# Routers moved into the expert stages, two attentions rewritten as overlapped steps, and a low-rank branch folded into weights

### Which function is being tuned?

```python
x = x + _L0_ffn_ref(_layernorm(x), w1, w2, router_w)        # 8 experts, 256 hidden, top 2
x = x + _L1_ffn_ref(_layernorm(x), ...)                     # 8 experts + 1 shared, 512 hidden, top 2, biases
x = x + _L2_attn_ref(_layernorm(x), w_in, w_out)            # 16 heads of 8 features, causal, alibi
x = x + _L3_xattn_ref(_layernorm(x), ctx, ...)              # diagonal self-attention, cross attention, FFN
x = x + _L3_ffn_ref(_layernorm(x), fast_b, w_fc, w_proj, u, v, gate)

# L0 experts
probs = softmax(x @ router_w.T); topk_weights, selected = top_k(probs, 2)
for e in range(8):
    ew = sum(topk_weights * (selected == e)); h = x @ w1[e].T
    out = out + (h[:, I:] * silu(h[:, :I]) @ w2[e].T) * ew
# L1 experts: top-2 weights divided by their sum
out = ffn(x, shared) + sum_e ew[e] * (gelu(x @ w1[e].T + b1[e]) @ w2[e].T + b2[e])
# last part
h = bitlinear(x, w_fc) + gate * (x @ v.T @ fast_b.T @ u.T)
y = bitlinear(relu(h) ** 2, w_proj)     # bitlinear: weights rounded to -1, 0, 1 times a mean
```

### Which lines change?

The router goes into the expert stage (`routed_experts`): one expert that needs no weight yet (the shared one, or expert 7, whose output is weighted as a whole) is computed for all groups first, while VectorE runs the router. The weights are written to DRAM and read back repeated over 128 partitions by DMA, so the matmuls that spread them go. The 8-feature attention is issued as 128 steps that overlap, with separate banks for transposes, half of whose copies move to VectorE. Diagonal attention and the dense feed-forward are issued as overlapped steps with two or more buffers. In the last part the weight loads start ahead of the layer norm, the rounding overlaps the feed-forward, the low-rank product is computed once as a weight matrix and added to the rounded one, and the square moves to GpSimd. Loops of the hardware become straight code. The diff is cut to its core.

```diff
-def layer_norm(nc, name, G, src, dst, gain=None, shift=None):
+def layer_norm(nc, name, G, src, dst, gain=None, shift=None, loads=None):
...
+                landed, pairs = loads
+                for into, s in pairs:
+                    sp.dma_start(into, s).then_inc(landed, 16)
...
-def top2_weights(nc, name, G, xn, router, router_b, n_shared, normalise, combT):
...
+def routed_experts(nc, name, G, xT, xn, router, router_b, n_shared, normalise, w1, w2, n_exp, n_hidden, gated, b1, b2):
...
+    FIRST = n_exp - 1 if n_shared else 0
+    REST = [e for e in range(n_exp) if e != FIRST]
+    UNITS = [(a, FIRST, c) for a in range(NG) for c in range(HC)] + [(NG + a, e, c) for a in range(NG) for e in REST for c in range(HC)]
+    N1, N2 = NG * HC, len(REST) * HC
+    LOW = E // 2
+    EXP_AT = 1
+    EVACUATIONS = {HC * (a + 1) + 1: a for a in range(NG)}
...
+        combT = st.sb("combT", [EW, TOK])
+        wt = [st.sb(f"wt{j}", [128, E, GT]) for j in range(2)]
...
+            for a in range(NG):
+                sp.wait_ge(stored, a + 1)
+                sp.dma_start(G["comb_dram"][a, :, :], combT[0:E, columns(a)]).then_inc(written, 16)
+                sp.wait_ge(written, 16 * (a + 1))
+                if a >= 2:
+                    sp.wait_ge(hid_ready, N2 * (a - 1))
+                    if not n_shared:
+                        sp.wait_ge(weighted, a - 1)
+                for part, landed in ((slice(0, LOW), low_in), (slice(LOW, E), high_in)):
...
+            def turn(a):
+                pe.wait_ge(comb_ready, 1)
+                after(pe, stored, a)
+                for k in range(GB):
+                    m = nc.tensor.transpose(turn_ps[:, k * S:(k + 1) * S], comb[:, a * GB + k, :], G["ident"][0:S, 0:S])
+                m.then_inc(turned, 1)
...
+            def project(v):
+                a, e, c = UNITS[v]
+                j = v % 2
+                x = xn[:, columns(a)]
+                if v == 0:
+                    pe.wait_ge(loaded_first, 16 * len(first))
+                if v == N1:
+                    pe.wait_ge(loaded_rest, 16 * len(rest))
+                after(pe, act_done, v - 1)
+                m = nc.tensor.matmul(gate_ps[j][:, 0:GT], w1_sb[:, e, parts[c]], x, start=True, stop=True)
+                if gated:
+                    if v - 2 < N1:
+                        after(pe, up_copied, v - 1)
+                    else:
+                        pe.wait_ge(prod_done, v - 1 - N1)
+                    m = nc.tensor.matmul(up_ps[j][:, 0:GT], w1_sb[:, e, parts[HC + c]], x, start=True, stop=True)
+                m.then_inc(hid_in, 1)
+            def reduce(v):
+                a, e, c = UNITS[v]
+                start = v == 0 or UNITS[v - 1][0] != a
+                stop = v + 1 == len(UNITS) or UNITS[v + 1][0] != a
+                if start and 2 <= a < NG + 2:
+                    pe.wait_ge(evacuated, a - 1)
+                elif start and a >= NG + 2:
+                    pe.wait_ge(out_added, a - 1 - NG)
+                if start and a >= NG and b2 is not None:
+                    pe.wait_ge(stored, a - NG + 1)
+                    nc.tensor.matmul(out_ps[a % 2][:, 0:GT], b2_sb[:, :], combT[:, columns(a)], start=True, stop=False)
+                    start = False
+                if v < N1:
+                    pe.wait_ge(hid_first, v + 1)
+                else:
+                    pe.wait_ge(hid_ready, v + 1 - N1)
+                nc.tensor.matmul(out_ps[a % 2][:, 0:GT], w2_sb[:, e, c, :], hid[v % 3][:, :], start=start, stop=stop).then_inc(hid_used, 1)
+            pe.wait_ge(loaded, 16 * len(loads))
             for b in range(B):
-                last = nc.tensor.matmul(logit_ps[:, b * E:(b + 1) * E], xn[:, b * S:(b + 1) * S], w_sb[:, :],
-                                        start=True, stop=True)
-            last.then_inc(logits_ready, 1)
...
+            for v in range(len(UNITS)):
+                project(v)
+                if v >= 2:
+                    reduce(v - 2)
+                if v in TURNS:
+                    turn(TURNS[v])
...
+            def unit(v):
+                a, e, c = UNITS[v]
+                j = v % 2
+                u = e * HC + c
+                act.wait_ge(hid_in, v + 1)
+                if gated:
+                    if v - 2 < N1:
+                        after(act, hid_first, v - 1)
+                    else:
+                        act.wait_ge(prod_done, v - 1 - N1)
+                    nc.scalar.activation(acted[j][:, :], gate_ps[j][:, 0:GT], ACT.Silu).then_inc(act_done, 1)
+                    if v < N1:
+                        nc.scalar.activation(up[j][:, :], up_ps[j][:, 0:GT], ACT.Copy).then_inc(up_copied, 1)
+                elif v < N1:
+                    after(act, hid_used, v - 2)
+                    nc.scalar.activation(hid[v % 3][:, :], gate_ps[j][:, 0:GT], ACT.Gelu_apprx_tanh, bias=b1_sb[:, u:u + 1]).then_inc(act_done, 1)
+                    act.wait_ge(act_done, v + 1)
+                    act.sem_inc(hid_first, 1)
+                else:
+                    after(act, hid_ready, v - 1 - N1)
+                    nc.scalar.activation(acted[j][:, :], gate_ps[j][:, 0:GT], ACT.Gelu_apprx_tanh, bias=b1_sb[:, u:u + 1]).then_inc(act_done, 1)
...
+        @block.gpsimd
+        def _(pool):
+            if gated:
+                for v in range(N1):
+                    j = v % 2
+                    pool.wait_ge(up_copied, v + 1)
+                    after(pool, hid_used, v - 2)
+                    nc.gpsimd.tensor_tensor(hid[v % 3][:, :], acted[j][:, :], up[j][:, :], ALU.mult).then_inc(hid_first, 1)
+            for a in range(NG):
+                pool.wait_ge(evacuated, a + 1)
+                part = y[:, columns(a)]
+                if not n_shared:
+                    wait_weights(pool, a, FIRST)
+                    nc.gpsimd.tensor_tensor(part, part, wt[a % 2][:, FIRST, :], ALU.mult).then_inc(weighted, 1)
+                    pool.wait_ge(weighted, a + 1)
+                nc.gpsimd.tensor_tensor(xT[:, columns(a)], xT[:, columns(a)], part, ALU.add).then_inc(pool_added, 1)
...
+            def add_out(a):
+                dve.wait_ge(hid_used, N1 + (a + 1) * N2)
+                dve.wait_ge(pool_added, a + 1)
+                nc.vector.tensor_tensor(xT[:, columns(a)], xT[:, columns(a)], out_ps[a % 2][:, 0:GT], ALU.add).then_inc(out_added, 1)
+            for v in range(N1, len(UNITS)):
+                a, e, c = UNITS[v]
+                j, n = v % 2, v - N1
+                dve.wait_ge(act_done, v + 1)
+                src = acted[j]
+                if gated:
+                    after(dve, hid_ready, n - 1)
+                    nc.vector.tensor_tensor(prod[j][:, :], acted[j][:, :], up_ps[j][:, 0:GT], ALU.mult).then_inc(prod_done, 1)
+                    dve.wait_ge(prod_done, n + 1)
+                    src = prod[j]
+                if c == 0:
+                    wait_weights(dve, a, e)
+                dve.wait_ge(hid_used, v - 2)
+                nc.vector.tensor_tensor(hid[v % 3][:, :], src[:, :], wt[a % 2][:, e, :], ALU.mult).then_inc(hid_ready, 1)
+                if a > NG and n % N2 == 2:
+                    add_out(a - NG - 1)
+            add_out(NG - 1)
...
+    STEPS = 4 * B
+    FILLS = [(kind, 0) for kind in "qkv"]
+    BEHIND = {}
+    for b in range(B):
+        fill = ("qkvo"[b % GB], b // GB + (1 if b % GB < 3 else -1))
+        if 0 <= fill[1] < NG:
+            BEHIND[b] = len(FILLS)
+            FILLS.append(fill)
+    FILLS.append(("o", NG - 1))
+    NUMBER = {fill: n for n, fill in enumerate(FILLS)}
...
-        prT = st.sb("prT", [S, H, S])
+        prT = [st.sb(f"prT{j}", [S, H, S]) for j in range(2)]
...
+        fill_ps = st.ps("fill", [128, BANK])
...
+        tps = [st.ps(f"t{j}", [128, BANK]) for j in range(2)]
...
-            for b in range(B):
-                for g in range(4):
-                    turn(b, g)
-                for u in next_units(b):
-                    project(u)
-                if b + 1 < B:
-                    for g in range(4):
-                        scores(b + 1, g)
-                if b % GB == 1 and b > GB:
-                    project_out(b // GB - 1)
-                values(b)
...
+            for s in range(-5, STEPS + 3):
+                if s % 2 and s + 5 < STEPS:
+                    scores(s + 5)
+                    scores(s + 6)
+                if 0 < s <= STEPS:
+                    turn(s - 1)
+                if s % 4 == 0 and s // 4 in BEHIND:
+                    fill(BEHIND[s // 4])
+                if s % 4 == 2 and s >= 6:
+                    values((s - 6) // 4)
+            fill(NUMBER["o", NG - 1])
...
+            for s in range(STEPS + 4):
+                if s < STEPS:
+                    softmax(s)
+                if s % 2 and 2 <= s < STEPS + 2:
+                    copy_turned(s - 2)
+                if s % 4 == 3 and s >= 7:
+                    copy_z((s - 7) // 4)
...
+            for s in range(-3, STEPS + 2):
```

(167 more changed lines are left out.)

712 lines of the change are left out of this document (287 added, 425 removed).

### Where does the old version spend its time?

How to read it: one execution, slowest core, us unless ns; L and a number is a source line. 1 busy time by engine, 2 the same in 40 slices (tenths; PEclk the granted TensorE clock), 3 DMA queues, 4 the chain that set the end, 5 groups by cost and what they waited for, 6 DMA issues and landing times. The chain is left out here.

```text
span 7233.3 us, 187535 instructions
## 1 busy us (share of the span) xinstructions
PE 6303.2 (87%) x75053; PEld 3922.4 (54%) x75053; DVE 4347.9 (60%) x10220; ACT 3847.3 (53%) x9411; POOL 1414.8 (20%) x986
## 2 busy tenths in 40 slices
PE   7978999997999979999998899667878986999878
PEld 4554555555445546666666344334555653666652
DVE  5757888885446557777775333443445754666631
ACT  4755777774126636666665333564435752666631
POOL 1212111110002234343441000221021211222200
PEclk9998999997999979999999899668989997999996
DMA  0006666662000046565652000002430002787700
GB/s 24 2 12 179 166 172 172 167 164 57 0 4 9 1 130 163 155 169 149 170 150 66 30 0 0 7 1 100 172 83 26 1 3 90 238 244 242 238 15 9
DMA packets 288115, 683.56 MB, mean 95 GB/s; under 512 B 114682, under 2 KB 145912, under 8 KB 286544
## 3 DMA queue, kind: packets, MB, share of 16 engines
q1 hardware_dynamic: 284240, 663.88, 31.6%
q0 software_dynamic: 3072, 8.46, 0.5%
HBM read 413.78 MB, written 242.88 MB: 91 GB/s over the span
## 5 line engine op out<-in xcount | busy, mean ns | idle before, releaser
L996 DVE CUSTOM_DVE_ANT_0 s4x_junk<-s4x_ps_ring,s4x_maskb 100x482 f32<-100x482 f32 (+1 forms) x1536 | 929.4, 656 | 277.4 <-PE s4x_ps_ring L718 244.3
L999 DVE TENSOR_REDUCE s1x_seg_max<-s1x_ps_ring 100x1 f32<-100x482 f32 (+1 forms) x1536 | 909.6, 653 | 176.7 <-PE s1x_ps_ring L718 174.8
L882 ACT ACTIVATE s4x_p<-s4x_ps_sc 128x800 f32<-128x800 f32 x768 | 601.4, 836 | 122.1 <-PE s4x_ps_sc L771 121.0
L882 ACT ACTIVATE s1x_p<-s1x_ps_sc 128x800 f32<-128x800 f32 x768 | 599.0, 836 | 66.1 <-PE s1x_ps_sc L771 65.6
L999 DVE TENSOR_REDUCE s10x_seg_max<-s10x_ps_ring 100x1 f32<-100x482 f32 (+1 forms) x768 | 460.9, 653 | 248.0 <-PE s10x_ps_ring L718 232.5
L718 PE MATMUL s1x_ps_ring<-s1x_kst,s1x_qmax 48*100 48x482 bf16 (+1 forms) x1536 | 414.9, 402 | 47.5 <-DVE s1x_seg_max L999 19.7
L379 DVE TENSOR_TENSOR s5f_hid<-s5f_acted,s5f_ps_wt 128x400 f32<-128x400 f32 x288 | 164.0, 571 | 328.9 <-ACT s5f_acted L356 227.3
L718 PE MATMUL s4x_ps_ring<-s4x_kst,s4x_qmax 48*100 48x482 bf16 (+1 forms) x1536 | 342.0, 394 | 18.9 <-DMA s4x_kst<-k_parts 15.1
L789 PE MATMUL s4x_ps_zps<-s4x_p,s4x_v 128*32 128x100 f32 x12288 | 345.4, 252 | 3.6 <-issue 3.6
L789 PE MATMUL s1x_ps_zps<-s1x_p,s1x_v 128*32 128x100 f32 x12288 | 347.3, 254 | 0.0
L356 ACT ACTIVATE s5f_acted<-s5f_ps_gate,s5f_b 128x400 f32<-128x400 f32 x288 | 170.8, 594 | 313.0 <-PE s5f_ps_gate L317 312.5
(11 more groups left out here) (678 smaller groups left out, 14267.4 us busy)
## 6 DMA issues: line engine op xcount, KB each, us to landing
k_parts<-s1x_k SPq DMA_DIRECT2D x192, 384.0 KB, 6.6
s1x_kst<-k_parts SPq DMA_DIRECT2D x256, 288.0 KB, 4.8
k_parts<-s4x_k SPq DMA_DIRECT2D x192, 384.0 KB, 6.7
s4x_kst<-k_parts SPq DMA_DIRECT2D x256, 288.0 KB, 4.7
k_parts<-s10x_k SPq DMA_DIRECT2D x192, 384.0 KB, 5.1
s10x_kst<-k_parts SPq DMA_DIRECT2D x128, 576.0 KB, 6.1
s7xa_ctx<-in_ctx SPq DMA_DIRECT2D x32, 768.0 KB, 4.4
s1x_ctx<-in_ctxT SPq DMA_DIRECT2D x32, 722.0 KB, 7.1
```

The source lines that it names most:

```text
L882: nc.scalar.activation(p[g % NP][:, :, :], sc[g % 2][:, :, 0:4 * S], ACT.Exp, scale=scale).then_inc(exp_done, 1)
L996: nc.vector.tensor_tensor_reduce(junk[((3 * pair + sg) * X + x) % 2][:, 0:w], bank[0:S, 0:w], maskb[bj][:, at:at + w], 1.0, -3.0e38, ALU.a ...
L999: nc.vector.tensor_reduce(top, bank[0:S, 0:w], AX.X, ALU.max).then_inc(ring_dve, 1)
```

### How fast was the old version?

| what | us |
|---|---|
| median of 3 runs | 7224.13 (7221.8 to 7235.65) |
| the profiled execution's own time | 7235.25 |
| its span in the profile | 7233.3 |
| PE, DVE, ACT, POOL busy | 6303.2, 4347.9, 3847.3, 1414.8 |
| first expert part, tiles s2... (from its layer norm to the next part's) | 1733.8 to 2144.0 (410.2) |
| second expert part, tiles s5... | 3934.9 to 4509.9 (575.0) |
| 8-feature attention part, tiles s6... | 4509.9 to 4943.7 (433.8) |
| last part, tiles s11... | 7019.0 to 7233.3 (214.3) |
| ScalarE busy and idle over the expert stage of the first and second | 324.2, 483.8 |
| ScalarE busy and idle over diagonal attention (tiles s10s), 8 groups | 117.2 |
| ScalarE busy and idle over the dense feed-forward (tiles s10f), 32 units | 54.6 |

### What was expected?

The prediction took TensorE to bound the expert stages, the chain the 8-feature attention, and waits for row minima or matmuls diagonal attention and the last stage. Gains summed to 457 us off 7224: 6767 us, 8 in 10 between 6690 and 6860.

### What happened to the run time?

The kernel now needs 7.4% less time.

The new kernel takes 6691.78 us (median of 4 runs, 6686.76 to 6692.02); its ratio to the kernel before is 0.9258, 95% interval 0.9242 to 0.9274. The profiled execution took 6691.7 us, its span is 6689.9 us. The kernel before took 7225.54 us in the same comparison (median of 4), so the new one is 534 us faster.

What follows compares the result with a forecast made beforehand.

Steps and rivals of the forecast that it cites:

- The spread matmuls: Expert stages: removing the 64 and 72 matmuls that spread the weights saves 45 and 50 us.
- The rest of the expert parts: Expert parts: about 0.70 us a matmul, from 324 us for 448 and 484 us for 656; gains 90 and about 100 us.
- The time ahead of the first full-width matmul: Expert parts: router, stage boundary and weight waits (56 and 61 us) go behind the first expert; some 20 us stay.
- The terms as written: Expert parts: spread matmuls 45 and 50 us, router 56 and 61 us with some 20 us staying; given as 90 and about 100.
- the other two terms: Expert parts: the removed spread matmuls (45 and 50 us) and the covered router (56 and 61 us, some 20 staying).
- The 8-feature attention: Its stage of 433.8 us, bound by its chain at clock 0.63, falls to 320 us in steps: 115 us less.
- ScalarE would become the limit: 8-feature attention in steps: ScalarE limits with some 225 us; waits and a low clock bring the estimate to 320 us.
- Diagonal attention: Its 117 us, over half ScalarE waiting for row minima, become 65 us when overlapped: 50 us less.
- The dense feed-forward: The dense feed-forward gives 8 us.
- The last part: Last stage: folding the low-rank branch removes 48 of 112 full-width matmuls; 214.3 us become about 120, 94 us less.
- The way to end slower: Expert stages: waits on repeated weights lower the clock; 968 matmuls cost about 0.6 us more each, about 7350 us; slower 0.03.
- the six gains forecast: Whole kernel: expert parts 90 and about 100, 8-feature attention 115, diagonal attention 50, dense feed-forward 8, last stage 94 us.

### Why was the prediction right in direction and too small?

**Main cause.** The kernel became 534 us faster because in four stretches, of its expert parts, the 8-feature attention, the last part and the part with diagonal attention, work and waiting were taken off the path that sets the time. They gave 234, 122, 115 and 67 us in the profiled executions, which differ by 543 us. The largest share is that of the two expert parts (410.2 to 308.0 and 575.0 to 443.3 us), which TensorE bounds, and three things left TensorE's path there:

- The 136 matmuls that spread the expert weights: putting them back cost 91 us (43.5 and 47.8), 0.672 us each.
- The time ahead of the first full-width matmul: 85 us less (75.5 to 35.5 and 82.2 to 37.5 us). The trace of before names 41.3 us as TensorE's waits for the router's chain (19.8 and 21.5), 31.1 us as waits for the expert stages' DMA (13.7 and 17.4), and 11.5 us as the router's transposes. Making TensorE wait for the new kernel's router put 26 us back.
- The pace of the matmuls that stay: the remaining 58 us. Issuing the second matmul of a hidden unit one unit behind the first, as before, put 43 us back, some 5 us of them in units that the kernel before did not have. The rest is not separated by a run; the trace of before shows longer distances, 1.3 to 2.0 us, at the end of each group of tokens.

**The spread matmuls**, forecast at 45 and 50 us from their count and a mean of 0.70 us: right, 43.5 and 47.8 us measured.

**The rest of the expert parts** is the step that failed. The forecast took about 0.70 us as what a matmul costs, before and after, and so put the pace of the matmuls that stay at no gain. It came to 0.70 us by taking the load waits off 324 us for 448 matmuls and 484 us for 656; but those waits lie ahead of these times, which are 0.72 and 0.74 us a matmul. A matmul that waits for nothing takes 0.672 us, and the difference was waiting that the change removed. From the first full-width matmul to the part's end the time went from 334.8 to 272.6 and from 492.8 to 405.8 us. That is 149 us less, of which 91 are the spread matmuls and 58 the pace; 43 us came back with the second matmul one unit behind the first, a distance that the forecast never mentioned.

The time ahead of the first full-width matmul was forecast well: some 95 us less in the two parts together, and 85 us measured. The terms as written, 56 and 61 us less "some 20 us" that stay, give 81 and 91 us with the spread matmuls, and not 90 and 100; the totals come out only with 10 us staying in each part. So the pace makes 58 us too little, the other two terms 14 us too much, and the expert parts 44 of the 86 us by which the parts' gains (543 us) exceed the 457 us forecast.

**The 8-feature attention**, forecast 320 us: 312.0 us, and in other runs of this same code 304 to 313 us. That the chain of steps was the bound before held: with the old order and half of the copies moved to VectorE the part took 434.5 us, no better than before. That ScalarE would become the limit is not borne out: it is busy 234.3 of the 312.0 us, and TensorE 271.8 us. The 320 us were 225 us of ScalarE and some 95 us allowed for waits and the clock, so that the size came out near is in part luck. In the old order a batch's scores shared banks with the last batch's transposes, and TensorE waited 136.2 us in all for GpSimd's product (26.5 us now). At one batch it sat idle for 3.01 us (4704.64 to 4707.65) while the next batch went through minimum, exponential and product:

```profile
4703.60 1.04 PE L1484 MATMUL s6a_ps_z<-s6a_prT,s6a_v 100*32 100x100 f32 x32
4707.65 0.91 PE L1475 MATMUL s6a_ps_b<-ident,s6a_pr 100*100 100x100 f32 x4 [3.01 <-POOL s6a_pr L1519]
```

The clock there rose only from 0.63 to 0.74, so part of the stage still runs at 1.2 GHz, as the forecast had allowed.

**Diagonal attention**, forecast 50 us less: with its layer norm it went from 141.6 to 77.7 us, 64 us less. The forecast's 65 us for the stage were too many, it takes some 53 us without the 24 us of the layer norm: ScalarE's copy of transposed probabilities came every 13 to 14 us before and comes every 4.0 to 4.9 us now. The dense feed-forward gave 4.6 of the 8 us forecast (54.6 to 50.0 us of ScalarE busy and idle).

**The last part**, forecast 94 us less, gave 114.6. The term that was mis-sized is the price of a matmul. The forecast scaled the whole part by the number of matmuls, 64 in place of 112, and so kept the price of before. The feed-forward went from 161.0 us (7064.89 to 7225.89, 1.44 us a matmul) to 59.6 us (6622.58 to 6682.13, 0.93 us a matmul). Before:

```profile
7064.89 1.67 PE L2056 MATMUL s11f_ps_lr<-xn,s_vT 128*128 128x400 f32 x2 [1.64 <-PEq L48]
7222.85 3.04 PE L2071 MATMUL s11f_ps_o<-s11f_hid,s_projT 128*128 128x400 f32 x4
```

After:

```profile
6622.58 3.04 PE L2352 MATMUL s11f_ps_h<-xn,s11f_fcT 128*128 128x400 f32 x4 [0.78 <-DVE s11f_fcT L2421]
6681.19 0.94 PE L2359 MATMUL s11f_ps_o<-s11f_hid,s11f_projT 128*128 128x400 f32 x2 [0.47 <-POOL s11f_hid L2395]
```

The steady feed-forward now runs at a granted clock of 1.00, that is 2.4 GHz. The steady stretch by engine, before and after:

```profile
7090.00:7220.00 130.00, 120.13 (x181) 42.20 (x180) 18.97 (x33) 19.76 (x39) 0.00 (x0) 0.63 0.00 0
```

```profile
6640.00:6681.00 41.00, 39.63 (x103) 17.23 (x102) 3.42 (x6) 13.08 (x26) 22.40 (x27) 1.00 0.00 0
```

Before, TensorE was busy 92% of the stretch at a granted clock of 0.63. Putting back matmuls in the low-rank branch's number and shapes, without its waits, cost 40.6 us and left the clock of the steady stretch at 1.00, so the number and the shapes of the matmuls did not lower it by themselves. What that kernel lacks of the old one are above all the two waits in each group of tokens for the low-rank result (0.58 and 0.84 us in the lines below, after which the starts of full-width matmuls lie 1.4 to 1.6 us apart) and the hardware loops; its added products also go to a bank of their own, and GpSimd makes the square. In the old kernel's timeline of TensorE:

```profile
7125.41 0.93 PE L2058 MATMUL s11f_ps_lr<-s11f_t,s_fbT 16*128 16x400 f32 x2 [0.58 <-ACT s11f_t L2082]
7127.19 1.50 PE L2063 MATMUL s11f_ps_h<-xn,s_fcT 128*128 x2 [0.84 <-ACT s11f_t L2085]
7128.62 1.70 PE L2065 MATMUL s11f_ps_h<-s11f_t,s_uT 16*128 16x400 f32 x2
```

Which of these differences lowered it was not run and stays open. The Trainium skill, TensorE: Matmul & The Clock Gate, Part 1, tells of two states of the clock, half when the engine has been idle and full when it has been busy. The mean of 0.63 lies between the two, in a stretch in which TensorE was busy 92% of the time, so this trace neither bears out nor refutes that waits this short lowered it. By the parts' times the 114.6 us are 40.6 us for the matmuls, some 61 us for the pace of those that stay, the clock among it, and some 13 us for the rounding and loading ahead of the feed-forward.

**The way to end slower**, a low clock in the expert parts at 7350 us, did not come: the clock is 0.97 over both parts (0.93 and 0.94 before, where the idle stretches ahead of the experts pulled it down; in the second part's expert stage it was 1.00 before too). The DMA that repeats the weights (16 times 800 KB in each part, about 5 us to land) never held TensorE up beyond half a microsecond in the first part. The price of that way was also sized off: 0.6 us more for a matmul is about what half the clock throughout would cost (0.67 us more), while at the 0.66 named for it 0.67 us become 1.02 us, 0.35 us more.

**The range** ended 1.8 us below the measured median, and by the ratio just above the new time. Five of the six gains forecast missed in the same direction, each sized too near to the kernel before, so their errors did not cancel.

### What carries over to other kernels?

Where TensorE bounds a stage, read the distance between starts of consecutive matmuls in the timeline, not the busy share or a mean: the gap between the smallest distance (0.672 us here) and the mean (0.72 and 0.74 us) is waiting that a change can remove. Issuing the dependent matmul one unit later was worth 43 us of it. Before waits are taken off a time to get a clean rate, check that the time holds them: here it did not, and the 58 us of waiting between matmuls went unseen. In the 8-feature attention, moving half of the copies to another engine gave nothing (434.5 against 433.8 us) while one batch's scores shared banks with the last one's transposes in the old order.

### What did the runs show of the hardware?

- A matmul that contracts over 16 partitions cost more than one over 128: a round of three took 2.41 us with a narrow one among them and 2.01 us without, at the same clock of 1.00. Over 40 narrow matmuls the part took 17.8 us more (140.2 against 122.4 us), 0.45 us each, with 0.40 us each in the steady rounds. The Trainium skill, TensorEngine Tiling (Array Packing), Key Properties, says that changing the tiling mode drains TensorE. The longer distances on both sides of the narrow matmul (0.77 and 0.86 in place of 0.67 us) agree with that; no run here isolates the mode.
- With the second matmul of a unit issued one unit behind the first, about two in five starts of the second expert part came 0.11 us late (0.78 against 0.67 us), and the records show no idle time for it. With two units between them the starts lie 0.67 us apart.
- The same 8-feature attention took 304 to 313 us in six profiles at clocks of 0.74 to 0.78, so a difference of under 10 us in this part is not read from one profile.
